# Two transformer layers put into one block, with the second layer's first two tiles projected inside the first layer's last feed-forward blocks

### Which function is being tuned?

```python
def _layer(x, wqkv, qs, ksc, wo, lg, lb, w1, b1, w2, b2):
    h = shift_token(x)                     # second half of the channels comes from the token before
    q, k, v = jnp.split(h @ wqkv, 3, axis=-1)          # 8 heads of 64
    q, k = l2norm(q) * qs, l2norm(k) * ksc
    q, k = rotary_xpos(q, k)               # tables by position
    o = local_attention(q, k, v)           # windows of 64 keys, each with the one before
    x = x + o @ wo
    h = layernorm(shift_token(x)) * lg + lb
    a, g = jnp.split(h @ w1 + b1, 2, axis=-1)          # 341 hidden channels each
    return x + (a * gelu(g)) @ w2 + b2
x = x + layers(layernorm(x))               # DEPTH = 2
```

### What does the change do?

Both layers go into one block. On TensorE, ScalarE and VectorE each layer's program is a generator; the first layer's program takes steps of the second's at three places of its tail (at two on VectorE). The tiles that both layers use get one shared buffer, the hidden products and gates leave the buffer that the attention uses, and the keys are kept for four tiles instead of all, with a copy of the last half tile at each wrap. The tables of the second layer are scaled ahead of the first layer's last deviation, instead of between its residual sums.

```diff
-        "kT": sb("k_t", [P, INNER // P, WIN + S]),
+        "kT": sb("k_t", [P, INNER // P, WIN + RING * P]),
+        "hid": sb("hidden", [P, 2, len(HCH), BLK]),
+        "gate": sb("gate", [P, 2, BLK]),
 ...
-    for layer in range(LAYERS):
-        with ExitStack() as part:
-            run_layer(nc, part, a, keep, w, layer, out, close if layer == 0 else None)
+    first = layer_programs(nc, ctx, a, keep, w, 0, out, close, None)
+    second = layer_programs(nc, ctx, a, keep, w, 1, out, None, first)
+    def one_into_other(engine, name):
+        following = second[name](engine, None)
+        for _ in first[name](engine, following):
+            pass
+        for _ in following:
+            pass
+    with nc.Block() as block:        # sync and gpsimd: first, then second; the others by one_into_other
 ...
     def x_bank(b):
-        return OB if b == 0 and not close else VB
+        return QK if b == 0 and prior else VB
 ...
     # turn_x(b) on TensorE
+            if prior:
+                pe.wait_ge(prior["x"], b + 1)
+                if b == 0:
+                    pe.wait_ge(prior["out copied"], T)
     # project(t, i)
+            if prior and t == 0 and i == 1:
+                pe.wait_ge(prior["normed copied"], T)
     # turn(t, 0)
+                if prior and t == 0:
+                    pe.wait_ge(prior["product"], C * NB)
     # scores(t)
-                        at = t * P + win * WIN
+                    at = t % RING * P + win * WIN
     # values(t)
+            elif prior:
+                pe.wait_ge(prior["x"], NB)
 ...
     # tensor: behind turn_x(0), and in rounds 0 and 1 behind project(i, 1)
+            yield
     # tensor: the tail, otherwise in the order of before
         hidden(2, 0)
         project_down(1)
+        if following:
+            next(following)
         hidden(2, 1)
         turn_normed((12, 13, 14, 15))
         hidden(2, 2)
         hidden(3, 0)
+        if following:
+            next(following)
         project_down(2)
         hidden(3, 1)
         hidden(3, 2)
+        if following:
+            next(following)
         project_down(3)
 ...
     # copy_k(t) on ScalarE
-                at = WIN + t * P
+            at = WIN + t % RING * P
+            if t % RING == RING - 1 and t + 1 < T:
+                act.activation(kT[:, :, 0:WIN], ps[:, VB, :].rearrange("p (n q) -> p n q", q=P)[:, :, WIN:P],
+                               ACT.Copy)
     # scalar: it yields behind copy_h(0), and in rounds 0 and 1 behind square(i, 1);
     # next(following) stands behind gelu(2, 0) and gelu(3, 0)
 ...
     # gpsimd, behind its rounds
             deviation_shifted(2)
-            deviation_shifted(3)
-            if layer + 1 < LAYERS:
-                pool.wait_ge(s_tab, 32)
+        if not last:
+            pool.wait_ge(s_s, 4 * (T - RING + 1))
+            pool.memset(kT[:, :, 0:WIN], 0.0)
+            pool.wait_ge(s_tab, 32)
+            for b in range(NB):
+                for i in range(2):
+                    scale_table(pool, w, layer + 1, i, slice(TPB * b, TPB * (b + 1))).then_inc(s_scaled, 1)
+        deviation_shifted(3)
             for b in range(NB):      # residual sums, as before
 ...
-                if layer + 1 < LAYERS:
-                    for i in range(2):
-                        scale_table(pool, w, layer + 1, i, tiles).then_inc(s_scaled, 1)
 ...
     # vector: it yields in rounds 0 and 1 behind sums(i)
         product(3, 0)
+        if following:
+            next(following)
         add_down(2)
         product(3, 1)
         product(3, 2)
+        if following:
+            next(following)
         add_down(3)
```

More of the change, by code:

```diff
@@ L902, in layers, with _ @@
              "picked": s_pick, "divided": s_on, "copied": s_ontc, "added": s_yadd}
-    for layer in range(LAYERS):
-        with ExitStack() as part:
-            run_layer(nc, part, a, keep, w, layer, out, close if layer == 0 else None)
+    first = layer_programs(nc, ctx, a, keep, w, 0, out, close, None)
[7 more added lines that the diff above has]
+    with nc.Block() as block:
+        @block.sync
+        def _(sp):
+            first["sync"](sp)
+            second["sync"](sp)
+        @block.tensor
+        def _(pe):
+            one_into_other(pe, "tensor")
+        @block.scalar
+        def _(act):
+            one_into_other(act, "scalar")
+        @block.gpsimd
+        def _(pool):
+            first["gpsimd"](pool)
+            second["gpsimd"](pool)
+        @block.vector
+        def _(dve):
+            one_into_other(dve, "vector")
 def scale_table(pool, w, layer, i, tiles):
@@ L934, in run_layer @@
     turned = (early[:, 0:2, BLK:2 * BLK], early[:, 2:4, BLK:2 * BLK])
[L936 to L942, removed]
+    norm, sub, pT, o, oT, nmax, rden, stat = (w[n] for n in ("norms", "sub", "pT", "o", "oT", "nmax", "rden", "stat"))
     QK, VB, SC, PA, OB = 0, 2, 3, 5, 6
@@ L1008, in run_layer @@
     FIRST_FFN = T + LAG_P - 1
-    with nc.Block() as block:
-        @block.sync
-        def _(sp):
-            if close:
[L1014 to L1081, removed]
-                at = WIN + t * P
[L1083 to L1110, removed]
-                if t >= 1:
-                    pe.wait_ge(s_e, 2 * HH * t)
-                rows = [slice(HALF * par, HALF * (par + 1)) for par in range(2)]
@@ new lines, in sync, with shift_values, shift_tokens @@
+    def sync(sp):
+        if close:
+            close["sync"](sp)
+        def shift_values(t):
+            if t >= 2:
+                sp.wait_ge(s_vs[t % 2], 32 * (t // 2))
+            sp.wait_ge(s_vc, t + 1)
+            sp.dma_start(vs[WIN:P, t % RING, :, :], v[0:WIN, t % RING, :, :]).then_inc(s_vs[t % 2], 16)
+            if t + 1 < T:
+                sp.dma_start(vs[0:WIN, (t + 1) % RING, :, :], v[WIN:P, t % RING, :, :]).then_inc(s_vs[t % 2], 16)
+        def shift_tokens(t):
+            if t >= 2:
+                sp.wait_ge(s_hs[t % 2], 48 * (t // 2))
+            if t >= HS:
+                sp.wait_ge(s_ht, t - HS + 1)
+            else:
+                sp.wait_ge(s_t, 2 * min(T, t + LAG_T))
+            sp.wait_ge(s_xa, t + 1)
+            half = slice(D // 2, D)
+            before = xa[P - 1:P, t - 1, half] if t else hT[0:1, 0:WIN]
+            sp.dma_start(tile_of(t)[:, 0:D // 2], xa[:, t, 0:D // 2]).then_inc(s_hs[t % 2], 16)
+            sp.dma_start(tile_of(t)[1:P, half], xa[0:P - 1, t, half]).then_inc(s_hs[t % 2], 16)
+            sp.dma_start(tile_of(t)[0:1, half], before).then_inc(s_hs[t % 2], 16)
+        for i in range(ROUNDS):
+            if 0 <= i - LAG_T < T:
+                shift_values(i - LAG_T)
+            if 0 <= i - LAG_O < T:
+                shift_tokens(i - LAG_O)
+            if i == T and not last:
+                sp.wait_ge(s_plain, 2 * T)
+                sp.wait_ge(s_turned, 2 * T)
+                for n in range(2):
+                    sp.dma_start(w["tab"][:, n, :, :, :], a["xpos"][n]).then_inc(s_tab, 16)
+        if last:
+            for b in range(NB):
+                sp.wait_ge(s_x, b + 1)
+                sp.dma_start(out[b * BLK:(b + 1) * BLK, :].rearrange("(t p) c -> p t c", p=P),
+                             x[:, TPB * b:TPB * (b + 1), :]).then_inc(s_store, 16)
+            sp.wait_ge(s_store, 16 * NB)
@@ new lines, in turn_probs, with values @@
+        def turn_probs(u):
+            t, par = divmod(u, 2)
+            pe.wait_ge(s_e, HH * (u + 1))
+            if u >= 1:
+                pe.wait_ge(s_pac, u)
+            for n in range(HH):
+                mm = pe.transpose(ps[:, PA, n * P:(n + 1) * P], sub[:, t % 2, par, n, :], ident[:, :])
+            mm.then_inc(s_pa, 1)
+        def values(t):
+            pe.wait_ge(s_pac, 2 * t + 2)
+            pe.wait_ge(s_vc, t + 1)
+            pe.wait_ge(s_vs[t % 2], shifted(t))
+            if t >= 1:
+                pe.wait_ge(s_vs[(t - 1) % 2], shifted(t - 1))
+                pe.wait_ge(s_o, t)
+            elif prior:
+                pe.wait_ge(prior["x"], NB)
+            for par in range(2):
@@ new lines, in values, with turn_out @@
+                        q = slice(win * WIN, (win + 1) * WIN)
+                        mm = pe.matmul(ps[q, OB + par, n * (LD + 1):(n + 1) * (LD + 1)], pT[:, par, n, q],
+                                       (vs, v)[win][:, t % RING, 2 * n + par, :],
+                                       start=n == 0, stop=n == HH - 1, skip_group_check=True)
+                        if n == HH - 1:
+                            mm.then_inc(s_av, 1)
+        def turn_out(t):
+            pe.wait_ge(s_o, t + 1)
+            now = min(t + LAG_O + 1, T)
+            pe.wait_ge(s_sq, 2 * now)
+            pe.wait_ge(s_turned, 2 * now)
+            pe.wait_ge(s_plain, 2 * now)
+            if t >= 1:
+                pe.wait_ge(s_xa, t)
+            for c in range(INNER // P):
+                mm = pe.transpose(ps[:, OT, c * P:(c + 1) * P], o[:, t % 2, c * P:(c + 1) * P], ident[:, :])
+            mm.then_inc(s_ot, 1)
```

(380 more changed lines are left out.)

563 lines of the change are left out of this document (122 added, 441 removed).

### What does the profiler show before the change?

One profiled execution on the slowest core, in us unless ns is written; L12 is line 12 of the kernel. 1 busy time (PEld: TensorE's weight loads), 2 busy tenths in 40 slices (PEclk: granted clock), 3 DMA queues, 4 the chain that ended last, 5 costly groups with the idle time before them and its releaser, 6 DMA issues. The chain is left out here.

```text
span 891.8 us, 20141 instructions
## 1 busy us (share of the span) xinstructions
PE 801.6 (90%) x7712; PEld 427.9 (48%) x7712; DVE 657.3 (74%) x1310; ACT 587.4 (66%) x1317; POOL 327.8 (37%) x287
## 2 busy tenths in 40 slices
PE   5868898999999999999989779999998689999987
PEld 2324433333323333334338446666755256666755
DVE  6768889899989999999404767877643467877643
ACT  4653475878668888888894377776742377776641
POOL 4420000000000000000004899999334798898331
PEclk9975889899969999999999999999999799999999
DMA  6000000000000000000007011111400011111101
GB/s 191 1 1 2 2 2 2 1 2 3 1 1 3 1 2 2 1 2 2 3 1 260 13 33 38 38 41 32 134 10 1 12 38 35 44 35 37 36 20 36
DMA packets 26531, 24.96 MB, mean 28 GB/s; under 512 B 12442, under 2 KB 19908, under 8 KB 26180
## 3 DMA queue, kind: packets, MB, share of 16 engines
q1 hardware_dynamic: 26436, 23.67, 9.7%
HBM read 12.13 MB, written 1.05 MB: 15 GB/s over the span
## 5 line engine op out<-in xcount | busy, mean ns | idle before, releaser
L678 DVE TENSOR_REDUCE max_part<-ps 128x1 f32<-128x512 f32 (+3 forms) x640 | 342.9, 603 | 24.7 <-PE ps L555 12.1
L634 ACT ACTIVATE probs<-ps 128x512 f32<-128x512 f32 (+3 forms) x640 | 289.5, 550 | 64.5 <-PE ps L571 36.2
L555 PE MATMUL ps<-k_stack,q_stack 48*128 48x512 bf16 (+3 forms) x640 | 165.7, 374 | 6.0 <-DVE max_part L678 2.0
L571 PE MATMUL ps<-q_stack,k_stack 50*128 50x512 bf16 (+3 forms) x640 | 165.1, 366 | 6.6 <-DMA q_stack<-max_rows 5.0
L586 PE MATMUL ps<-probs,v_rows 128*32 128x512 f32 (+3 forms) x1280 | 154.1, 554 | 2.6 <-ACT early L640 1.6
L661 POOL CAST max_high<-max_neg 128x16 bf16<-128x16 f32 x16 | 3.1, 196 | 366.6 <-DVE max_neg L685 366.6
L1416 POOL TENSOR_TENSOR norms_l<-norms_l,minus_half 128x16 f32<-128x16 f32 x32 | 93.8, 2930 | 2.7
L555 PEld LDWEIGHTS ps<-k_stack,q_stack 48*128 48x128 bf16 x640 | 48.9, 97 | 91.0 <-DVE max_part L678 43.8
L571 PEld LDWEIGHTS ps<-q_stack,k_stack 50*128 50x128 bf16 x640 | 47.7, 95 | 89.6 <-DVE max_part L678 38.5
L1493 DVE TENSOR_TENSOR early<-ps,xpos_tab 128x512 f32<-128x512 f32 x64 | 41.5, 687 | 64.1 <-PE ps L1098 53.6
L1408 POOL TENSOR_TENSOR early<-early 128x1024 f32<-128x1024 f32 x32 | 75.5, 2360 | 19.5 <-DVE early L1480 19.5
(11 more groups left out here) (120 smaller groups left out, 1319.1 us busy)
## 6 DMA issues: line engine op xcount, KB each, us to landing
v_shifted<-v_l SPq DMA_DIRECT2D x62, 130.0 KB, 2.3
early<-in_rope SPq DMA_DIRECT2D x4, 512.0 KB, 8.1
xpos_tab<-in_xpos SPq DMA_DIRECT2D x2, 1024.0 KB, 6.5
wqkv<-in_wqkv SPq DMA_DIRECT2D x2, 768.0 KB, 7.6
xpos_tab<-in_xpos SPq DMA_DIRECT2D x2, 768.0 KB, 9.7
x_rows<-in_x SPq DMA_DIRECT2D x4, 256.0 KB, 3.8
q_stack<-max_rows SPq DMA_DIRECT2D x64, 2.0 KB
early<-xa SPq DMA_DIRECT2D x32, 32.0 KB
```

The source lines that it names most:

```text
L555: mm = pe.matmul(dst, qs[own(par), pair, t // TPB, t % TPB * P:(t % TPB + 1) * P], ks[own(par), pair, c, 0:keys], start=True, stop=not diag)
L571: mm = pe.matmul(dst, ks[own_with_max(par), pair, kt // TPB, kt % TPB * P:(kt % TPB + 1) * P], qs[own_with_max(par), pair, q, off:BLK], st ...
L634: act.activation(probs[:, s % DEPTH, j // 2, par, 0:BLK - off], ps[:, plan.slot_bank[plan.score_slot[s][j]], 0:BLK - off], ACT.Exp, scale= ...
L678: dve.tensor_reduce(mpart[:, t % 2, 2 * par + pair % 2, c:c + 1], ps[:, plan.unit_bank[n], 0:width(n)], X_AXIS, ALU.max).then_inc(s_smr, 1)
```

### What were the times without the change?

| what | before |
|---|---|
| time, median of 3 runs | 896.66 us (895.35 to 896.98) |
| profiled execution, its own time | 893.65 us |
| span of the profiled execution | 891.8 us |
| TensorE busy | 801.6 us (90%) |
| VectorE busy | 657.3 us (74%) |
| ScalarE busy | 587.4 us (66%) |
| GpSimd busy | 327.8 us (37%) |
| mean granted TensorE clock | 0.955 |

### Did it help?

Change in run time: -1.6%.

| what | before | after |
|---|---|---|
| time, median of 4 runs | 896.0 us (895.24 to 896.98) | 881.32 us (880.21 to 884.41) |
| ratio to before | 1 | 0.9841, 95% interval 0.9813 to 0.9869 |
| span of the profiled execution | 891.8 us | 880.2 us |
| TensorE busy | 801.6 us | 799.1 us |
| GpSimd busy | 327.8 us | 328.0 us |

The kernel became faster by 14.2 us by the ratio (0.0159 x 896.0; the interval reaches from 11.7 to 16.8 us). No engine has noticeably less to do: the busy times change by at most 2.5 us.

A forecast was written before the change was run, and what follows sets the result against it. The prediction took the kernel, where the change acts, as bound first by the seam between the layers, then by GpSimd. 13.4 - 0.8 - 0.5 gave about 12 us gained: 884.5 us, between 880.5 and 889.5 us.

The forecast's parts named there:

- The first rounds are GpSimd's: Second layer's first rounds: they wait for GpSimd's pipeline, busy 11.69 of 12 us; moving its first rotation moves all rounds behind.
- The first rotation starts 13.4 us earlier: Seam between the layers: GpSimd's first second-layer rotation can start near 682 us instead of at 695.42 us.
- Tile 1 holds GpSimd up by 0.8 us: Second layer's tile 1, projected behind the last product: may delay GpSimd by some 0.8 us, an estimate.
- The copies of keys cost 0.5 us: ScalarE, three added half-size key copies per layer: at most 1.8 us for six, of which 0.5 us counted.
- The tail might grow by more than the head start: First layer's feed-forward tail: interleaved work and table scalings delay it, giving about 900 us; chance of slower 0.04.
- TensorE's projections are not what limits the first rounds: Second layer's first rounds: TensorE, busy 10.28 of 12 us at granted clock 0.76, is not the limit there.

### Why was the prediction right, and the step that missed?

The forecast was 884.5 us (880.5 to 889.5), 12 us below before; measured were 881.32 us, 14.2 us below by the ratio. The main cause is the head start of GpSimd's pipeline: the second layer's first rotation comes 13.64 us earlier, counted from the first layer's last rotation (58.94 instead of 72.58 us). With all interleaving kept and only GpSimd's start held back by 9.55 us, 9.0 us of the gain were lost; with no interleaving at all and everything else of the change kept, only 1.1 us of the gain remained.

- *The first rounds are GpSimd's.* Right. From the second layer's tile 1 to its tile 5 GpSimd takes 7.57 to 7.60 us a tile, before and after, and is busy for 97% of that. Moving its first rotation moved the rounds behind it: held back by 9.55 us, it left the last rotation 9.33 us late. The Trainium skill, page "GPSIMD Engine Reference", section "Elementwise — side-by-side cycle accounting", puts a two-input addition of 2048 elements on GpSimd at 1.96 times VectorE's time. The trace agrees nearly, with 1.84 times: the 128x1024 rotation, an addition, took 2.35 us, and VectorE's pair of products of the same total size, which reads one input from PSUM, 1.28 us.
- *The first rotation starts 13.4 us earlier.* Right: 13.64 us, and on the path that was forecast. The product ahead of it came 0.44 us later than before (679.51 against 677.75 us, less the 1.32 us that the profiled executions stand apart), where 0.7 us had been allowed, and VectorE's products for tile 0 followed it at once and ended 2.76 us behind it, where 2.7 us had been counted.
- *Tile 1 holds GpSimd up by 0.8 us.* Too much: the step from tile 0 to tile 1 went from 7.70 to 7.83 us, 0.13 us more. Tile 1's projection has to stand inside the tail, though: moved behind it, it left GpSimd idle for 4.59 us.
- *The copies of keys cost 0.5 us.* Hardly any is seen. Over the whole of the first layer, with three of them, the offset of the two profiled executions goes from 1.35 to 1.32 us, and between the second layer's tiles 6 and 15, where two of its three are made, the gain goes from 14.76 to 14.66 us. ScalarE's busy time rose by 1.5 us in all (587.4 to 588.9 us).
- *The tail might grow by more than the head start.* It grew, by less, and it did not matter. The last sum of the first layer came 2.9 us later (691.89 against 687.65 us, less 1.32 us), but GpSimd, already in its second tile, does not wait for it.
- *TensorE's projections are not what limits the first rounds.* This holds for the pace of those rounds, but it gave TensorE's low clock there no term, and that missed 1.3 us. Before, TensorE was busy for 5.87 of 10.50 us behind the seam, and its granted clock was 0.75 to 0.83 in the rounds that follow. In the round of tile 1 the way from GpSimd's normalised tile to ScalarE's copy of the values took 5.72 us, against 4.45 us in the change. ScalarE and TensorE stayed that much late, and when TensorE became the limit (busy for 9.20 of the 9.34 us from tile 5 to tile 6), it cost 1.3 us: in the change that step took 8.07 us. In the kernel before with eight matmuls added in idle time, the clock was 1.00, the way took 4.40 us, and tile 6 came 1.32 us earlier. So in the traces of before and after the head start was 13.64 us and the clock 1.27 us, less 0.25 us for the holding up of tile 1 and small rests: 14.66 us at the last tile.

It is not shown that the interleaving earns the 1.27 us. With no interleaving the clock was 0.84 and 0.71 during GpSimd's first two tiles and 1.00 during the third, the way took 4.41 us, and 1.29 us were won from tile 0 to tile 6. With only tile 0 projected inside the tail the low clock (0.78) fell one round later, and the step was 9.40 us. So it counts in which round the low clock falls, and one trace of each kernel does not tell whether the kernel decides that.

The profiled execution then gave 1.68 us back in the second layer's tail (67.85 us from the last rotation to the last sum, instead of 66.17), where the clock was 0.82. Whether that belongs to the change or to chance stays open; see the last section.

That the sum of 12 us lay so near is partly luck. The two delays that were counted, 0.8 and 0.5 us, hardly came, and the clock's 1.27 us were not in it; the 1.68 us of the tail, not in it either, took more than half of that back, so that the last sum came 12.98 us earlier in the traces. The times alone do not tell 12 us from 14.2 us, as both lie in the interval from 11.7 to 16.8 us.

### What carries over to other kernels?

Where a software pipeline restarts at a seam, find the engine that sets the pace of the first rounds, here one that shows only 37% busy over the whole span, and give *that* engine its first input as early as the order of the others allows; filling gaps of the busiest engine was worth much less by itself: with GpSimd held back 5.2 of the 14.2 us were left. Feed it its second input early too, before its first is done, or part of the head start is lost again (7 us by the ratios with only the first one early). Look at the clock of the rounds behind an idle seam as well: TensorE came out of this one at 0.71 to 0.84 in three kernels, which cost 1.3 us in the one where the low clock still held in a round whose short chain was waited for, and none of that in the two where it was over by then.

### What did the runs show of the hardware?

Eight matmuls with unread results, put into TensorE's idle time in the second layer's first three rounds of the kernel before, raised TensorE's busy time in the 15 us from 689 to 704 us from 8.36 to 11.92 us, and the granted clock of the 12 us behind that from 0.76 to 1.00. The Trainium skill, page "TensorE: Matmul & The Clock Gate", section "What's actually happening", says that "the default state is throttled, and activity releases the throttle". The trace agrees, as the clock stayed up where TensorE had been given more to do. The clock's two levels are 1.2 and 2.4 GHz, and a figure between them is a stretch that held both: in before, 711 to 713 us show 0.50, 714 to 716 us show 1.00, and the whole from 710.70 to 718.27 us shows 0.83.

The same idle gap can cost clock time or not. In the second layer's tail TensorE waits 2.12 us for a product in before and after alike. The timeline of before, where the matmuls behind the gap ran at a granted clock of 1.00:

```profile
867.17 1.95 PE L1197 MATMUL ps<-early,w 128*128 128x512 f32 x4 [2.12 <-DVE early L1555]
```

The timeline of after, where they ran at 0.54:

```profile
853.82 3.48 PE L1233 MATMUL ps<-early,w 128*128 128x512 f32 x4 [2.12 <-DVE hidden L1615]
```

The same four matmuls took 1.95 and 3.48 us. From the last rotation to the last sum the profiled executions show 66.17, 66.14 and 66.16 us (the kernel before, the change without its interleaving, the change with GpSimd held back) or 67.85, 67.84 and 67.80 us (the change, the kernel before with the added matmuls, the change with only tile 0 projected early), with nothing between. In the first three the four matmuls took 1.95 or 1.96 us, in the others 3.48, 2.75 and 2.65 us, each time behind a wait of 2.09 to 2.12 us. One trace of each kernel does not tell whether the moment at which the gap falls is fixed by the kernel or varies from run to run.

What sets GpSimd's pace is not its largest operation. Of the 7.58 us a tile, 2.35 us are the addition of 128x1024 elements and 1.90 us the product with the norms of the same size, but 2.93 us the power that gives the inverse norms, on 128x16 elements alone:

```profile
685.86 2.93 POOL L1477 TENSOR_TENSOR norms<-norms,minus_half 128x16 f32<-128x16 f32 x1
```
